# Attention keys of batch 0 projected by 448 columns, its values projected among its first scores

## The diff under test

Seven pieces of 448 pixels replace the four of 896 (the last 448). All have room in one tile, `xp_f`, where the low part of layer 0's activations lay; six are loaded before the last four chunk sums are stored and the seventh two stores later. The split tiles form a ring of three. The stage projects keys alone. Batch 0's values are loaded back from the spills in groups of four tiles and projected between its first scores by the code that serves later batches. ScalarE waits for all spills ahead of the first scores' evacuation, as before.

```diff
@@ tiles @@
-    xp_f = [place(f"xp_f{i}", [PART, HALVES, PIECE], at=scores_at + i * 3 * HALVES * PIECE * 4)
-            for i in range(2)]
-    xp_hi = [place(f"xp_hi{i}", [PART, HALVES, PIECE], F32R,
-                   at=scores_at + (i * 3 + 1) * HALVES * PIECE * 4) for i in range(2)]
-    xp_lo = [place(f"xp_lo{i}", [PART, HALVES, PIECE], F32R,
-                   at=scores_at + (i * 3 + 2) * HALVES * PIECE * 4) for i in range(2)]
+    xp_f = place("xp_f", [PART, NCH, HALVES, CHUNK], at=pad_at[1])
+    xp_at = pad_at[1] + NCH * wide
+    xp_hi = [place(f"xp_hi{i}", [PART, HALVES, CHUNK], F32R, at=at)
+             for i, at in enumerate((xp_at, xp_at + 2 * wide, o_at))]
+    xp_lo = [place(f"xp_lo{i}", [PART, HALVES, CHUNK], F32R, at=at)
+             for i, at in enumerate((xp_at + wide, xp_at + 3 * wide, xn_hi_at))]
@@ SyncE, the end of layer 0 @@
+            def load_first(j):
+
+                sp.dma_start(xp_f[:, j], s_spill[:, :, j * CHUNK:(j + 1) * CHUNK])\
+                  .then_inc(xp_loaded[j // (NCH - 1)], 16)
+
+            for b in range(BATCH):
+                sp.wait_ge(staged_in[b], 16 * 3 * BLOCKS * NCH)
+            sp.wait_ge(s_stored[0], 16 * NCH)
+            for j in range(NCH - 1):
+                load_first(j)
             for b in range(BATCH):
                 finish(NCH - 1, b, sums_after(NALL - BATCH + b + 1, N_DVE - 1), False)
-
+                if b == 1:
+                    sp.wait_ge(s_stored[0], 16 + 16 * NCH)
+                    load_first(NCH - 1)
 
@@ SyncE, the start of layer 1 @@
-            def spill_piece(q):
-
-                sp.wait_ge(xp_split, q + 1)
-                w = PIECES[q]
+            load_residual(0)
+            for j in range(NCH):
+                sp.wait_ge(xp_split, j + 1)
                 for t, spill in ((xp_hi, hi_spill), (xp_lo, lo_spill)):
-                    sp.dma_start(spill[:, :, q * PIECE:q * PIECE + w],
-                                 t[q % 2][:, :, 0:w].bitcast(F32)).then_inc(xp_spilled[q % 2], 16)
-
-            for q, w in enumerate(PIECES):
-                if q >= 2:
-                    spill_piece(q - 2)
-                sp.dma_start(xp_f[q % 2][:, :, 0:w],
-                             s_spill[:, :, q * PIECE:q * PIECE + w]).then_inc(xp_loaded[q % 2], 16)
-            load_residual(0)
-            sp.wait_ge(xp_spilled[0], 2 * 16)
-            for at in range(SKIPPED, SKIPPED + 2):
-                load_query(0, at)
-            for q in range(len(PIECES) - 2, len(PIECES)):
-                spill_piece(q)
-            for i in range(2):
-                sp.wait_ge(xp_spilled[i], 2 * 2 * 16)
+                    sp.dma_start(spill[:, :, j * CHUNK:(j + 1) * CHUNK],
+                                 t[j % XP_RING][:, :, :].bitcast(F32))\
+                      .then_inc(xp_spilled[j % XP_RING], 16)
+                if 2 <= j < 2 + XP_RING:
+                    sp.wait_ge(xp_spilled[j - 2], 2 * 16)
+                    if j < 4:
+                        load_query(0, SKIPPED + j - 2)
+                    if j >= 3:
+                        load_values(0, j - 3)
+            for i in range(XP_RING):
+                sp.wait_ge(xp_spilled[i], 2 * 16 * ((NCH - 1 - i) // XP_RING + 1))
             sp.dma_start(xn[:, :, :], s_spill[:, :, NCH * CHUNK:(NCH + 1) * CHUNK])\
               .then_inc(xn_loaded, 16)
+            for q in range(2, VGROUPS):
+                load_values(0, q)
 
@@ ScalarE @@
-            units = proj_units()
-            at = 0
-            for q, w in enumerate(PIECES):
-                act.wait_ge(xp_loaded[q % 2], (q // 2 + 1) * 16)
-                for k in range(HALVES):
-                    A(xp_f[q % 2][:, k, 0:w], xp_f[q % 2][:, k, 0:w], ACT.Identity,
-                      bias=c1("bias4", 2)[:, k:k + 1], scale=c1("scale4", 2)[:, k:k + 1])\
-                        .then_inc(xp_normed, 1)
-                for u in (u for u in units if u[0] == q - 1):
-                    act.wait_ge(proj_done, at + 1)
-                    A(u[2], ps_unit(at, u), ACT.Copy).then_inc(proj_hi, 1)
-                    at += 1
-            for u in (u for u in units if u[0] == len(PIECES) - 1):
-                act.wait_ge(proj_done, at + 1)
-                A(u[2], ps_unit(at, u), ACT.Copy).then_inc(proj_hi, 1)
-                at += 1
+            for j in range(NCH + 1):
+                if j < NCH:
+                    act.wait_ge(xp_loaded[j // (NCH - 1)], 16 if j == NCH - 1 else 16 * (NCH - 1))
+                    for k in range(HALVES):
+                        A(xp_f[:, j, k], xp_f[:, j, k], ACT.Identity,
+                          bias=c1("bias4", 2)[:, k:k + 1], scale=c1("scale4", 2)[:, k:k + 1])\
+                            .then_inc(xp_normed, 1)
+                for h in range(HALVES if j else 0):
+                    u = HALVES * (j - 1) + h
+                    act.wait_ge(proj_done, u + 1)
+                    A(t_hi[:, h, (j - 1) * CHUNK:j * CHUNK], ps[:, u % SRING, 0:CHUNK], ACT.Copy)\
+                        .then_inc(proj_hi, 1)
 
@@ VectorE @@
-            units = proj_units()
-
-            def lows(q, at):
-                for u in (u for u in units if u[0] == q):
-                    dve.wait_ge(proj_hi, at + 1)
-                    dve.tensor_tensor(u[3], ps_unit(at, u), u[2].bitcast(F32), ALU.subtract)\
+            for j in range(NCH + 1):
+                if j < NCH:
+                    i = j % XP_RING
+                    dve.wait_ge(xp_normed, HALVES * (j + 1))
+                    if j >= XP_RING:
+                        dve.wait_ge(proj_done, HALVES * (j - XP_RING + 1))
+                        dve.wait_ge(xp_spilled[i], 2 * 16 * (j // XP_RING))
+                    copy(xp_hi[i][:, :, :], xp_f[:, j]).then_inc(xp_hi_done, 1)
+                    dve.wait_ge(xp_hi_done, j + 1)
+                    dve.tensor_tensor(xp_lo[i][:, :, :], xp_f[:, j], xp_hi[i][:, :, :].bitcast(F32),
+                                      ALU.subtract).then_inc(xp_split, 1)
+                for h in range(HALVES if j else 0):
+                    u = HALVES * (j - 1) + h
+                    px = slice((j - 1) * CHUNK, j * CHUNK)
+                    dve.wait_ge(proj_hi, u + 1)
+                    dve.tensor_tensor(t_lo[:, h, px], ps[:, u % SRING, 0:CHUNK],
+                                      t_hi[:, h, px].bitcast(F32), ALU.subtract)\
                         .then_inc(proj_lo, 1)
-                    at += 1
-                return at
-
-            at = 0
-            for q, w in enumerate(PIECES):
-                dve.wait_ge(xp_normed, q * HALVES + HALVES)
-                if q >= 2:
-                    dve.wait_ge(proj_done, sum(u[0] <= q - 2 for u in units))
-                    dve.wait_ge(xp_spilled[q % 2], 2 * 16)
-                i = q % 2
-                copy(xp_hi[i][:, :, 0:w], xp_f[i][:, :, 0:w]).then_inc(xp_hi_done, 1)
-                dve.wait_ge(xp_hi_done, q + 1)
-                dve.tensor_tensor(xp_lo[i][:, :, 0:w], xp_f[i][:, :, 0:w],
-                                  xp_hi[i][:, :, 0:w].bitcast(F32), ALU.subtract)\
-                    .then_inc(xp_split, 1)
-                if q:
-                    at = lows(q - 1, at)
-            lows(len(PIECES) - 1, at)
 
@@ TensorE @@
-            for at, u in enumerate(proj_units()):
-                pe.wait_ge(xp_split, u[0] + 1)
-                pe.wait_ge(proj_lo, at + 1)
-                products(ps_unit(at, u), u[1]).then_inc(proj_done, 1)
-            pe.wait_ge(proj_lo, UNITS + USLACK)
+            for j in range(NCH):
+                pe.wait_ge(xp_split, j + 1)
+                for h in range(HALVES):
+                    u = HALVES * j + h
+                    pe.wait_ge(proj_lo, u + 1)
+                    o, pairs = slice(h * PART, (h + 1) * PART), []
+                    for k in range(HALVES):
+                        xh, xl = xp_hi[j % XP_RING][:, k], xp_lo[j % XP_RING][:, k]
+                        pairs += [(at_hi[:, k, o], xh), (at_hi[:, k, o], xl), (at_lo[:, k, o], xh)]
+                    products(ps[:, u % SRING, 0:CHUNK], pairs).then_inc(proj_done, 1)
+            pe.wait_ge(proj_lo, T_UNITS + USLACK)
 
...
             def scores_of(b, before):
-                if before is not None:
-                    pe.wait_ge(t_lo_done, T_UNITS * (before + 1))
+                if b:
+                    pe.wait_ge(t_lo_done, T_UNITS * b)
                 for i in range(NMT):
                     qk(b, 0, i)
-                    if before is not None:
-                        if i == AT_SPREAD_ONLY:
-                            spread_inverses(b * NCH - 1)
-                        if i >= V_FIRST:
-                            v_of(before, i - V_FIRST)
-                if before is not None:
-                    for v in range(V_STEPS, V_TURN):
-                        v_of(before, v)
+                    if b and i == AT_SPREAD_ONLY:
+                        spread_inverses(b * NCH - 1)
+                    if i >= V_FIRST:
```

(97 more changed lines are left out.)

## What the kernel has to compute

```python
# layer 0: 32 paths of conv 1x1 - BN - ReLU - conv 3x3 - BN - ReLU - conv 1x1 - BN - ReLU,
# summed, plus x, then a batch norm over all batches (BN4)
x = _bn_nchw(jnp.sum(y, axis=1) + x, g4, be4)          # (4, 256, 56, 56)
# layer 1: attention over the N = 3136 pixels of each batch
q = jnp.einsum('oc,bcn->bon', Wq, xt)
k = jnp.einsum('oc,bcn->bon', Wk, xt)
v = jnp.einsum('oc,bcn->bon', Wv, xt)
energy = jnp.einsum('bon,bom->bnm', q, k)
attn = jax.nn.softmax(energy, axis=-1)
out = jnp.einsum('bcm,bnm->bcn', v, attn).reshape(B, C, H, W)
return gamma * out + x
```

## Baseline

| | |
|---|---|
| median of 3 runs | 3018.52 us (3015.82 to 3021.6) |
| the profiled execution's own time | 3021.66 us |
| its span in the profile | 3019.9 us |
| TensorE (PE) busy over the span | 2769.8 us, 92% |
| VectorE (DVE) busy | 2276.2 us, 75% |
| ScalarE (ACT) busy | 1687.6 us, 56% |
| 1000 to 1029.5 us: PE busy, granted clock | 7.93 us, 0.56 |
| 1029.5 to 1073 us (batch 0's projections): PE busy, granted clock | 40.15 us, 0.88 |
| the same stretch: DVE busy, ACT busy | 25.72 us, 19.92 us |
| the same stretch: DMA engines' mean busy share, GB/s | 0.68, 244 |

### Its profile

The page is one execution under the profiler, slowest core; times in us unless marked ns, Lnnn a source line. Parts: engine busy times, 40 slices in busy tenths (PEclk is TensorE's granted clock), DMA queues, the critical chain, the costliest instruction groups (busy, mean ns, idle before and its releaser), DMA issues.

```text
span 3019.9 us, 47042 instructions
## 1 busy us (share of the span) xinstructions
PE 2769.8 (92%) x12817; PEld 2335.6 (77%) x12817; DVE 2276.2 (75%) x3383; ACT 1687.6 (56%) x3086; POOL 1462.7 (48%) x1000
## 2 busy tenths in 40 slices
PE   7996488888888699999999999999999999999997
PEld 3885355555555589998888998989999888999996
DVE  3417699999999658777767778775877776677777
ACT  4314245545545256666656666665666665666665
POOL 3000499999998014544433444551444443344445
PEclk9998688988888699999999999999999999999999
DMA  6000312222221411111142111123111114100000
GB/s 190 0 0 0 76 46 80 68 64 75 73 66 55 149 40 62 61 43 55 62 136 75 45 43 55 61 86 110 62 61 43 55 61 131 41 26 24 24 24 18
DMA packets 121033, 184.72 MB, mean 61 GB/s; under 512 B 22514, under 2 KB 110898, under 8 KB 120882
## 3 DMA queue, kind: packets, MB, share of 16 engines
q1 hardware_dynamic: 120914, 183.37, 19.4%
HBM read 111.57 MB, written 51.38 MB: 54 GB/s over the span
## 4 chain that ended last, share of the span: by engine, by line
PE 73%; issue 12%; DVE 10%; POOL 1%; ACT 1%; DMA 1%; SPq 1%; DVEq 1%; POOLq 0%; ACTq 0%
PE ps L1327 72%; DVE buf L1135 5%; DVE p_lo L1208 1%; POOL buf L731 1%; DVE p_f L1275 1%; DMA xq_lo<-lo_spill 1%; SPq L483 0%; PE ps L1552 0%; DVEq L1124 0%; ACT y_raw L814 0%; DVE path_w L279 0%; DMA x_ring<-in_x 0%; PE ps L1413 0%; DVE y_hi L974 0%; DVE y_lo L1070 0%
## 5 line engine op out<-in xcount | busy, mean ns | idle before, releaser
L758 POOL TENSOR_TENSOR p_sum<-p_f,p_sum 128x448 f32<-128x448 f32 (+1 forms) x644 | 761.9, 1183 | 677.0 <-DVE p_lo L1208 674.7
L1327 PE MATMUL ps<-staged,path_w 98*128 98x448 f32 x1792 | 555.3, 449 | 138.0 <-DVE buf L1135 95.9
L1135 DVE SCALAR_TENSOR_TENSOR buf<-ps,buf 128x896 f32<-128x896 f32 x625 | 631.6, 1086 | 22.4 <-issue 10.4
L1201 DVE TENSOR_TENSOR row_max<-ps,row_max 128x448 f32<-128x448 f32 (+1 forms) x644 | 399.6, 620 | 313.8 <-ACT scores L898 313.5
L1327 PEld LDWEIGHTS ps<-staged,path_w 98*128 98x128 f32 x1792 | 365.3, 226 | 327.8 <-DVE buf L1135 260.2
L925 ACT ACTIVATE p_hi<-p_f 128x448 fp32r<-128x448 f32 (+1 forms) x700 | 405.1, 579 | 334.1 <-PE ps L1327 329.6
L1208 DVE TENSOR_TENSOR p_lo<-p_f,p_hi 128x448 fp32r<-128x448 f32 (+1 forms) x700 | 542.8, 776 | 2.7 <-ACT p_hi L925 0.9
L1327 PE MATMUL ps<-p_hi,v_hi 128*128 128x448 f32 (+1 forms) x1400 | 524.1, 374 | 18.3 <-DVE p_lo L1208 17.5
L731 POOL TENSOR_TENSOR buf<-buf,buf 128x896 f32<-128x896 f32 x243 | 513.5, 2113 | 48.6 <-ACT buf L852 29.1
L1327 PE MATMUL ps<-xq_hi,t_hi 128*128 (+3 forms) x1400 | 529.2, 378 | 0.9 <-DVE v_lo L1173 0.9
L1327 PE MATMUL ps<-p_hi,v_lo 128*128 128x448 f32 (+1 forms) x1400 | 513.7, 367 | 0.0
(11 more groups left out here) (177 smaller groups left out, 2754.0 us busy)
## 6 DMA issues: line engine op xcount, KB each, us to landing
xq_hi<-hi_spill SPq DMA_DIRECT2D x43, 448.0 KB, 4.0
xq_lo<-lo_spill SPq DMA_DIRECT2D x43, 448.0 KB, 4.6
x_ring<-in_x SPq DMA_DIRECT2D x28, 448.0 KB, 4.4
staged<-y_hi SPq DMA_DIRECT2D x224, 56.0 KB, 2.0
x_again<-in_x SPq DMA_DIRECT2D x28, 448.0 KB, 3.5
s_spill<-buf SPq DMA_DIRECT2D x28, 448.0 KB, 3.2
x_res<-s_spill SPq DMA_DIRECT2D x28, 448.0 KB, 4.2
out<-o_buf SPq DMA_DIRECT2D x28, 448.0 KB, 2.9
```

The source lines that it names most:

```text
L758: pool.tensor_tensor(p_sum[0:m, :], p_f[0:m, i % FRING], (p_f[0:m, 0] if i == 1 else p_sum[0:m, :]), ALU.add)\
L1135: dve.scalar_tensor_tensor(acc, ps[:, s:s + 2, 0:CHUNK], 0.0, acc if i or like else x_again[0][:, :, :], ALU.max, ALU.add).then_inc(dve_re ...
L1201: dve.tensor_tensor(row_max[0:m, :], ps[0:m, i % SRING, 0:CHUNK], scores[0:m, 0] if i == 1 else row_max[0:m, :], ALU.max)\
L1327: return nc.tensor.matmul(out, lhsT, rhs, start=start, stop=stop)
```

## Timing with the edit

Run time stayed within half a per cent, down by 0.47%.

| | before | after |
|---|---|---|
| median | 3018.52 us (3014.67 to 3025.55, 5 runs) | 3005.77 us (3002.59 to 3007.64, 5 runs) |
| ratio after/before | | 0.9953, 95% interval 0.9937 to 0.997 |
| the profiled execution's own time, its span | 3021.66, 3019.9 us | 3007.64, 3005.9 us |
| TensorE busy | 2769.8 us | 2773.3 us |
| BN4's constants begin | 1016.38 us | 1004.63 us |

The change saves 12.75 us by the medians. The last three lines, read from the timelines of both kernels, split the 15.50 us by which the profiled execution is ahead at `diag`. Of them, 11.75 us are there before layer 1 has begun. The way from the constants to the first product takes 5.83 us for 13.12 (7.3 saved, as forecast), and the way from there to `diag` takes 81.90 for 78.36, 3.5 us *more*, where 5 us less were forecast.

A forecast was written before the change was run, and what follows sets the result against it. The prediction took TensorE to bound the kernel where the change acts, once it runs after waiting 20.00 us. The last maximum comes 12.5 us sooner, 1.5 us is given back: 3018.5 - 11 = 3007.5 us, range 3001.5 to 3013.5.

The forecast's parts named there:

- The first product starts near 1022.3, about 7 us earlier: Start of layer 1: early loads leave the chain before the first product, and the rest halves to 3.2 us.
- Projecting the keys: Layer 1's key stage: VectorE feeds TensorE at 3.4 us a piece, 24 us for seven, 1 us for last remainders.
- The fear that TensorE would stay at the lower clock: Key stage: a sparser TensorE stays at the lower clock throughout, one part of the strongest way to a slower kernel.
- The values between the scores: Batch 0's first scores: four tiles at 1.22 us and 21 at 1.92 us, with values between, give 45 us.
- the 12.5 us forecast: End of batch 0's first scores: the last maximum comes at about 1093 against 1105.77, 12.5 us less.
- I give back 1.5 us for slow clock and for spills that the first evacuations now wait for sooner.: Layer 1's keys and first scores: 1.5 us lost to slow clock and to earlier waits for spills.
- its way to slower: Layer 1: spills, query and value loads crowd into some 25 us; with slow clock costing 20 us, 3026 us; slower 0.05.
- Nothing behind this stretch changes, so all of it should reach the end.: After batch 0's first scores: work is unchanged, so the whole saving reaches the end, 3018.5 - 11 = 3007.5 us.
- The forecast's 11 us: Whole kernel: the net saving taken from 3018.5 us to reach 3007.5 us.

## Afterwards

### Why the total came out as forecast and the reason did not

The forecast was 3007.5 us, and 3005.77 us were measured. The agreement is luck: the prediction did not have the gain of some 12 us in layer 0 that was measured, and it priced at 1.5 us a wait in layer 1 that cost 9.7.

**The main cause of the measured 12.75 us is one instruction fewer at the start of VectorE's program.** The change drops an unneeded increment of a counter there, and so moves VectorE's loop of layer 0 by one instruction. Before, that loop stalled VectorE for 2.5 to 2.7 us once a turn, five times, 12.9 us in all, and 23 packets of an instruction queue moved between 520 and 960 us; after, neither. The old kernel with nothing but this increment taken out took 3004.38 us, ratio 0.9953, as much as the whole change; the new kernel with the increment put back took 3017.2 us, ratio 0.9997 (0.9987 to 1.0007). The same increment behind the loop cost nothing, 3003.5 us.

Step by step, where "the stretch" runs from the first of BN4's constants (the factors of the batch norm that opens layer 1) to `diag`, the first step that spreads the maxima of batch 0's first scores:

- *"The first product starts near 1022.3, about 7 us earlier", as the pieces are loaded ahead and are half as wide.* Right. From BN4's constants to the first product the kernel took 13.12 us and takes 5.83: 7.3 us less. With the loads alone put back late it took 3012.01 us, and the wait for the first product was 3.9 us longer; the load's share was 3.9 us, the halved piece's about 3.4 (7.3 less 3.9).
- *Projecting the keys: 3.4 us a piece, 24 us for seven, 1 us for the last remainders.* Right: 25.2 us. The fear that TensorE would stay at the lower clock throughout it did not come true: the granted clock was 0.93.
- *The values between the scores, 45 us from the first tile of scores to the last maximum.* Right where nothing else interferes: the tiles are 1.92 us apart. With the wait for the spills (the stores of the split pieces to DRAM) moved to the first score tile that overlaps them, the stretch took 78.4 us, 13.1 us less than before (91.5), against the 12.5 us forecast.
- *"I give back 1.5 us for slow clock and for spills that the first evacuations now wait for sooner."* **This is the term that failed.** ScalarE waited 12.92 us for the last spill and TensorE 7.67 us behind it. From 1047.9 us, just before TensorE went on, to 1051.0 the granted clock was 0.50, where it was 1.00 with the wait moved; half speed over these 3.1 us costs about 1.6 us by estimate. Moving the wait alone took the kernel from 3005.77 to 2996.06 us: the term is 9.7 us by the medians, 9.3 us in the stretch (87.7 less 78.4), not 1.5, and 7.67 and 1.6 together come to those 9.3. The prediction named this very mechanism as its way to slower and gave its 1.5 us no sum. The sum was within reach: the last spill was issued at 1037.52 as the last of fourteen, with a load of the residual, four of queries and four of values among them. These 23 transfers move 10.8 MB, which takes 44 us at the 244 GB/s of the old kernel's stage and took 40.5 us here (1007.3 to 1047.8, mean 267 GB/s), while the last keys were done some 28 us after the first of them was issued. The kernel before had the same wait, but it issued its last spill at 1061.04 us and its first score tile was evacuated only at 1075.62: the last products of keys and values ran while the spills landed.
- *"Nothing behind this stretch changes, so all of it should reach the end."* Right within some 2 us: from `diag` to the end the profiled executions took 1912.1 us before and 1913.5 after. What it left out is what lies *ahead* of the stretch, which was taken as unchanged because no line of its work was. In the profiled executions that gave 11.75 us.

So the intended part brought little. In the two profiled executions the stretch took 87.7 us for 91.5, 3.8 us less. The old kernel without the increment, whose stage is the same, took 88.6; the old execution shows a granted clock of 0.66 from 1045.5 to 1055.5 us and that one shows 1.00 in the answering stretch, so up to 2.9 of the 3.8 us may be the clock's alone, and against that run the stretch without the spill wait is 10.2 us shorter, not 13.1. By timed runs the new kernel with the increment put back against the old one gives between 4 us less and 2 us more. The forecast's 11 us were 12.5 less 1.5. In the profiled executions the stretch gave 13.1 less 9.3, the loop in layer 0 gave 11.75, and 1.5 were lost behind: 14.0 us, where the medians differ by 12.75.

What stays open is the rule of the stall. Thirty-three more instructions ahead of the new kernel's loop did not bring it back (3004.58 us), one did, so it is not a border that the loop merely lies behind. No other offset was tried. That the stall is a wait for VectorE's own instructions, and that the 23 packets (queue 14 in the profile's DMA view) carry them, is inferred from the packets and the stalls coming and going together; no trace names the engine that fetches.

### What to carry to other kernels

When a change removes or adds even one instruction ahead of a loop on any engine, compare the loops' turn times in both traces before crediting the change, and look for waits put down to "issue", once per turn, beside packets of an instruction queue; a single unused instruction put in or taken out tells position from substance. When a stage is made shorter on the compute side, add up the bytes that must have landed before its end and divide them by the rate the stage's row shows: a wait that was hidden behind the work you removed is the new end. Place a wait for a reused buffer at the first tile that really overlaps it; here that was the sixteenth of 25 score tiles, and moving it there was worth three quarters of what the whole change measured.

### What the runs showed of the hardware that was not expected

- A loop on VectorE with the same work and the same neighbours ran 92.2 us a turn at one place in the instruction stream and 2.6 us less one instruction earlier or 32 later. With the stall, 0.19 MB of instructions moved in 440 us; without it none, from which it is inferred that the loop's instructions then stayed with the engine over its turns.
- In the profile such a stall has no name of its own: in one execution four of five are put down to "issue" (the engine waited for nothing shown), in another four of five to GpSimd, at the same length of 2.4 to 2.7 us.
- After TensorE had stood 7.67 us its next product took 0.74 us for 0.36, and the granted clock was 0.50 (the level of 1.2 GHz) from 1047.9 to 1051.0 us, where the same work had 1.00 (2.4 GHz) once the wait was moved. The removal of the wait was worth 9.7 us by the medians where the wait itself was 7.7; that the rest is the clock is an argument from these rows, not shown apart.
